# Unread matrix products ahead of TensorE's waits, later weight loads moved, and new orders at both ends of a two-layer decoder

### What is the reference?

```python
def reference(x, ctx_2048, mask_BxS2_ff1, ...):
    x = _layernorm(x + _L0_attn_ref(x, ...))             # 16 heads of 16, causal softmax
    x = _layernorm(x + _L0_xattn_ref(x, ctx_2048, ctx_2048))   # same, keys and values from ctx
    x = _layernorm(x + _L0_ffn_ref(x, ...))              # gate over 16 experts, mixed q, k, v, causal attention,
                                                         # output products of 16 experts
    x = _layernorm(x + _L1_attn_ref(x, ...))             # 16 query heads, 4 key/value heads
    x = _layernorm(x + _L1_xattn_ref(x, ctx_2048, ctx_2048, mask_BxS2_ff1, ...))  # linear attention, relu features
    x = _layernorm(x + _L1_ffn_ref(x, ...))              # gated 704-wide layer with 8 low-rank experts
    return x
```

### What does the change do?

Three things change together. First, TensorE issues products whose results nobody reads, into a bank that the next step overwrites anyway: before the steps named in a table (`IDLE_PE`), five of 256 columns ahead of the wait for the first group of probabilities of each attention of turn 0 and one of 384 columns ahead of each of the other three groups, and 13 of 128 columns at the very start (7 in the block that fills constants, 6 in the main block). Second, `late_weights` (the weights of attention in layer 1) is no longer issued with the context load of turn 1 but behind the first load of the gate weights. Third, the HEAD and TAIL tables of all engines are replaced by other orders with other banks; the repeating ORDER tables stay as they are. The semaphore `const_sb` gets one more count, for the first memset.

```diff
 FROM, TO = 7, 18
 HEAD_PE = """
-A0 q@0 | A0 v@1 | A0 k@4 | A0 sc0@6152 | A0 rT@6 | A0 pv0@7 | A0 pj@0 | A0 xT@4 | A0 sc1@0325 | A0 pv1@4 | A0 oT@6
-A1 v@2 | A1 q@3 | M0 xT@4 | M0 lg@6 | M0 wT@1 | A1 k@5 | A1 sc0@6501 | C0 k@3 | C0 v@4 | M0 e.0@7 | M0 e.1 | M0 e.2
-M0 e.3 | A1 rT@3 | A1 pv0@4 | A1 pj@5 | M0 e.4 | A1 xT@6 | M0 e.5 | A1 sc1@1506 | M0 e.6 | M0 e.7 | M0 qkT@4 | M0 s@2
-M0 pT@2 | M0 ao@2 | M0 o.0@2 | M0 o.1 | M0 o.2 | M0 o.3 | A1 pv1@0 | C0 fk@6154 | A1 oT@2 | A2 q@3 | C0 kv@0 | M1 xT@4
-M1 lg@4 | B0 xT@1 | B0 q@0 | M1 wT@2 | B0 v@4 | B0 k@7 | B0 sc@2507 | A2 v@1 | A2 k@3 | A2 sc0@7605
+A0 q@1 | A0 k@7 | A0 v@2 | A0 sc0@3521 | A0 rT@2 | A0 pv0@0 | A0 pj@2 | A0 xT@0 | A0 sc1@5716 | A0 pv1@0 | A0 oT@3
+A1 q@4 | A1 k@7 | A1 v@3 | M0 xT@0 | M0 lg@3 | A1 sc0@1034 | C0 k@5 | M0 wT@7 | C0 v@1 | M0 e.0@2 | M0 e.1 | M0 e.2
+A1 rT@0 | A1 pv0@7 | A1 pj@6 | M0 e.3 | A1 xT@5 | M0 e.4 | A1 sc1@6571 | M0 e.5 | M0 e.6 | M0 e.7 | M0 qkT@2 | M0 s@3
+M0 pT@2 | M0 ao@1 | C0 fk@3402 | M0 o.0@5 | M0 o.1 | M0 o.2 | M0 o.3 | A1 pv1@3 | A1 oT@0 | A2 q@5 | C0 kv@3 | M1 xT@5
+M1 lg@0 | B0 xT@5 | B0 q@0 | B0 v@6 | B0 k@4 | M1 wT@7 | B0 sc@5207 | A2 v@1 | A2 k@3 | A2 sc0@2375
 """
...
 F7 z
 """
 TAIL_PE = """
-M12 e.0@7 | M12 e.1 | M12 e.2 | M12 e.3 | M12 e.4 | B11 rT@0 | B11 pv@6 | M12 e.5 | M12 e.6 | B11 pj@0 | M12 e.7
...
+F13 h.5 | M15 wx.0 | M15 wx.1 | M15 wx.2 | M15 wx.3 | M15 wx.4 | F13 n | M15 wx.5 | M15 wx.6 | M15 wx.7 | B14 n3
+M15 wa.0 | M15 wa.1 | M15 wa.2 | M15 wa.3 | C15 vm | B14 xb | B14 n4 | M15 n | F14 h.0 | F14 h.1 | F14 h.2 | F14 h.3
 F14 h.4 | F14 h.5 | B15 n3 | B15 xb | B15 n4 | F14 n | F15 h.0 | F15 h.1 | F15 h.2 | F15 h.3 | F15 h.4 | F15 h.5
 F15 n
 """
 HEAD_SP = """
-A0 lq | A0 lc | A1 lq | A0 lx | A1 lc | A2 lq | A1 lx | M0 ws | M0 wb | A2 lc | A3 lq | A2 lx | C0 lm | C1 lm | M1 ws
-M1 wb | C2 lm | A3 lc | A4 lq | A3 lx | M2 ws | M2 wb | C3 lm | A4 lc
+A0 lq | C0 lm | A0 lc | A1 lq | A0 lx | A1 lc | A2 lq | A1 lx | M0 ws | M0 wb | A2 lc | A3 lq | A2 lx | C1 lm | M1 ws
+M1 wb | A3 lc | A4 lq | A3 lx | M2 ws | M2 wb | C2 lm | A4 lc | C3 lm
 """
 ORDER_SP = """
 A2 lq | A3 lx | M4 ws | M4 wb | F7 st | C3 lm | A2 lc
 """
 TAIL_SP = """
-F11 st | A15 lx | M14 ws | M14 wb | M15 ws | M15 wb | F12 st | C15 lm | F13 st | F14 st | F15 st
+A15 lx | F11 st | M14 ws | M14 wb | M15 ws | M15 wb | C15 lm | F12 st | F13 st | F14 st | F15 st
 """
+
+
+
+IDLE_PE = """
+A0 pj 1 | A0 xT 4 | M0 e.0 8 | A1 pj 1 | M0 pT 1 | M0 o.0 2 | A2 sc0 2 | M1 e.0 2 | F14 d.0 1 | B15 pj 1 | B15 fq 1
+B15 nd 1 | B15 pj4 3 | F15 xT 4
+"""
+IDLE_BANK = ((256, 256, 256, 256, 256), (384,))
+WARM_PRE, WARM_MAIN = 7, 6
 
 
 def entries(head, table, tail):
@@ -299,6 +308,12 @@
         bank_of = {(f"{stage} {step}", turn): [ps[int(b)] for b in banks]
                    for stage, turn, step, banks in entries(HEAD_PE, ORDER_PE, TAIL_PE) if banks}
 
+        idle_of = {}
+        for entry in IDLE_PE.replace("\n", "|").split("|"):
+            if entry.strip():
+                stage, step, n = entry.split()
+                idle_of[stage[0], int(stage[1:]), f"{stage[0]} {step}"] = int(n)
+
         def bank(step, n=0):
             return bank_of[step, stages[step[0]].turn][n]
 
@@ -422,7 +437,7 @@
 
             @pre.vector
             def _(dve):
-                nc.vector.memset(ones, 1.0)
+                nc.vector.memset(ones, 1.0).then_inc(const_sb, 1)
                 nc.vector.memset(neg_half[:, :], -0.5)
                 nc.vector.memset(neg_half16[:, :], -0.5)
                 nc.vector.memset(eps[:, :], LN_EPS)
@@ -431,6 +446,12 @@
                 nc.vector.memset(A.vc[:, :, :], 0.0)
                 nc.vector.memset(B.va[:, :, :, :], 0.0)
                 nc.vector.memset(C.vb[:, :, :], 1.0)
+
+            @pre.tensor
+            def _(pe):
+                pe.wait_ge(const_sb, 1)
+                for _ in range(WARM_PRE):
+                    nc.tensor.matmul(ps[7][:, 0:P], ones, ones, start=True, stop=True)
 
             @pre.scalar
             def _(act):
@@ -515,9 +536,6 @@
                     if A.turn:
                         sp.wait_ge(A.vc_sb, nth(A.vc_sb, 0))
                         load(A.cx[:, :], seq(ctx_in, A.turn), A.c_ld)
-                    if A.turn == 1:
-                        late_weights()
-
                 def a_quadrants():
                     if A.turn:
                         sp.wait_ge(A.xT0_sb, nth(A.xT0_sb, 0))
@@ -541,6 +559,7 @@
                     for g in range(G):
                         load(M.wbc[:, g, :], gate[G * g:G * g + G, :].rearrange("e t -> (e t)").unsqueeze(0).broadcast_to([P, BANK]), M.w_ld[g // 2])
                     if M.turn == 0:
+                        late_weights()
                         last_weights()
 
                 def c_tokmask():
@@ -579,6 +598,17 @@
                     taken[b.name] = (s, nth(s, n))
                     return b
 
+                def idle_products(stage, turn, step, part):
+
+                    name = ".".join([step] + [str(i) for i in part])
+                    n = idle_of.get((stage, turn, name), 0)
+                    if n:
+                        b = bank(name)
+                        if b.name in taken:
+                            pe.wait_ge(*taken[b.name])
+                        for _ in range(n):
+                            nc.tensor.matmul(b[:, 0:D], ident, wqkv0[:, 0, 0:D], start=True, stop=True)
+
                 def turned(b, src, done):
                     for c in range(KC):
                         mm = nc.tensor.transpose(b[:, c * P:(c + 1) * P], src[:, c * P:(c + 1) * P], ident)
@@ -614,8 +644,10 @@
                 def probs_turned_alone(S, step, k):
 
                     for g in range(G):
+                        b = opened(step, S.probT_sb, 2 * k + g // 2 + 1, g)
+                        for n in IDLE_BANK[1 if g else 0]:
+                            nc.tensor.matmul(b[:, 0:n], ident, wqkv0[:, 0, 0:n], start=True, stop=True)
                         pe.wait_ge(S.prob, nth(S.prob, G * k + g + 1))
-                        b = opened(step, S.probT_sb, 2 * k + g // 2 + 1, g)
                         for h in range(G):
                             mm = nc.tensor.transpose(b[:, h * P:(h + 1) * P], S.probs[:, g, h * P:(h + 1) * P], ident)
                         mm.then_inc(alone_ps, 1)
@@ -676,7 +708,7 @@
                     pe.wait_ge(A.probT_sb, nth(A.probT_sb, 2))
                     b = opened("A pv0", A.oT_sb, 1)
                     if A.turn == 0:
-                        pe.wait_ge(const_sb, 2)
+                        pe.wait_ge(const_sb, 3)
                         for c in range(KC):
                             nc.tensor.matmul(b[:, D:D + E0], ones, simsq[:, c, :], start=(c == 0), stop=(c == KC - 1))
                     values_summed(A, b, lambda c, g, par: A.va[:, 8 * c + 2 * g + par, :])
@@ -964,8 +996,11 @@
                     "F d": f_down,
                     "F z": f_down_lora,
                 }
+                for _ in range(WARM_MAIN):
+                    nc.tensor.matmul(ps[7][:, 0:P], ones, ones, start=True, stop=True)
                 for stage, turn, step, part in periods(HEAD_PE, ORDER_PE, TAIL_PE):
                     stages[stage].turn = turn
+                    idle_products(stage, turn, step, part)
                     steps[step](*part)
 
             @block.scalar
@@ -989,7 +1024,7 @@
                 def a_q():
                     act.wait_ge(A.q_ps, nth(A.q_ps, 1))
                     if A.turn == 0:
-                        act.wait_ge(const_sb, 1)
+                        act.wait_ge(const_sb, 2)
                     else:
                         act.wait_ge(A.y_sb, nth(A.y_sb, 0))
                     for m, (q, keep) in enumerate(((A.qe, even), (A.qo, odd))):
```

More of the change, by code:

```diff
@@ L84 @@
-B15 xT4@1 | B15 q4@0 | B15 fq@6573 | B15 nd@01 | F14 z | B15 pj4@1 | F15 xT@2 | F15 r@21 | F15 b.0@2 | F15 b.1@7
-F15 b.2@3 | F15 rT@2 | F15 b.3@0 | F15 b.4@2 | F15 l.0@4 | F15 b.5@3 | F15 l.1@5 | F15 l.2@1 | F15 l.3@4 | F15 l.4@6
-F15 d.0@75 | F15 d.1 | F15 d.2 | F15 l.5@1 | F15 d.3 | F15 d.4 | F15 d.5 | F15 z
+M12 e.0@7 | M12 e.1 | M12 e.2 | B11 rT@5 | M12 e.3 | M12 e.4 | B11 pv@0 | A13 rT@3 | B11 pj@6 | M12 e.5 | M12 e.6
+B11 xT4@5 | M12 e.7 | B11 q4@2 | A13 pv0@0 | B11 fq@2573 | M12 qkT@1 | A13 pj@0 | M12 s@3 | B11 nd@14 | M12 pT@5
@@ new lines @@
+M12 ao@3 | A13 xT@7 | A13 sc1@0523 | M12 o.0@7 | M12 o.1 | B11 pj4@2 | M12 o.2 | M12 o.3 | F11 xT@3 | C12 k@4
+C12 v@0 | F11 b.0@2 | C12 fk@3564 | F11 r@71 | F11 b.1@2 | F11 b.2@0 | C12 kv@6 | A13 pv1@5 | B12 xT@4 | A13 oT@3
+B12 q@7 | F11 rT@5 | B12 v@0 | B12 k@2 | A14 q@5 | F11 l.0@4 | F11 l.1@0 | F11 l.2@3 | F11 l.3@4 | B12 sc@2067
+M13 xT@1 | A14 v@3 | M13 lg@2 | F11 b.3@0 | F11 d.0@16 | F11 d.1 | F11 d.2 | F11 b.4@7 | F11 b.5@3 | M13 wT@0
+A14 k@2 | F11 l.4@3 | F11 l.5@4 | A14 sc0@7520 | C13 k@4 | C13 v@3 | F11 d.3 | F11 d.4 | F11 d.5 | M13 e.0@5 | M13 e.1
@@ new lines @@
```

(53 more changed lines are left out.)

76 lines of the change are left out of this document (40 added, 36 removed).

### What did one profiled run look like?

The page is one execution under the profiler, slowest core; times in us unless marked ns, Lnnn a source line. Parts: engine busy times, 40 slices in busy tenths (PEclk is TensorE's granted clock), DMA queues, the critical chain, the costliest instruction groups (busy, mean ns, idle before and its releaser), DMA issues.

```text
span 1280.4 us, 25619 instructions
## 1 busy us (share of the span) xinstructions
PE 1190.0 (93%) x9194; PEld 897.5 (70%) x9194; DVE 994.9 (78%) x2226; ACT 679.7 (53%) x2511; POOL 459.4 (36%) x581
## 2 busy tenths in 40 slices
PE   4688999999999999999999999999999999999967
...
PEclk8597999999999999999999999999999999999988
...
## 3 DMA queue, kind: packets, MB, share of 16 engines
...
## 4 chain that ended last, share of the span: by engine, by line
PE 74%; DVE 12%; ACT 9%; issue 3%; POOL 1%; DMA 1%; SPq 0%; DVEq 0%; ACTq 0%; POOLq 0%
PE ps L730 24%; PE ps L593 7%; ACT a_probs L982 7%; PE ps L599 6%; PE ps L887 5%; PE ps L897 5%; PE ps L912 4%; PE ps L628 3%; PE ps L609 3%; DVE probsT L1249 3%; PE ps L915 3%; PE ps L584 3%; PE ps L758 2%; PE ps L788 2%; DVE b_xT L1406 2%
## 5 line engine op out<-in xcount | busy, mean ns | idle before, releaser
L730 PE MATMUL ps<-wmoe,m_wx 128*128 128x384 f32 x1024 | 345.6, 492 | 5.1 <-issue 2.8
L730 PEld LDWEIGHTS ps<-wmoe,m_wx 128*128 128x128 f32 x1024 | 192.1, 192 | 132.7 <-issue 9.1
L982 ACT ACTIVATE a_probs<-a_probs,a_nmax 128x128 f32<-128x128 f32 x512 | 197.8, 388 | 63.4 <-DVE a_nmax L1229 63.4
L1158 POOL TENSOR_TENSOR m_wx<-m_wbc,m_xT 128x512 f32<-128x512 f32 x128 | 162.3, 1274 | 177.0 <-PE ps L730 137.9
L1249 DVE STREAM_TRANSPOSE probsT<-a_probs 32x512 f32<-32x512 f32 x300 | 210.3, 701 | 8.4 <-ACT a_probs L982 4.2
L1180 POOL TENSOR_TENSOR f_gu<-f_gu 128x384 f32<-128x384 f32 x96 | 93.6, 1000 | 115.2 <-ACT f_gu L1076 114.9
L758 PE MATMUL ps<-wmo,m_wbc 128*128 128x256 f32 x512 | 120.1, 389 | 1.8 <-POOL m_wbc L1165 1.8
L758 PEld LDWEIGHTS ps<-wmo,m_wbc 128*128 128x128 f32 x512 | 98.0, 194 | 17.1 <-issue 2.0
L1249 DVE STREAM_TRANSPOSE probsT<-b_probs 32x512 f32<-32x512 f32 x150 | 104.9, 699 | 2.1
L1127 POOL TENSOR_TENSOR a_ve<-a_mv,eps 128x1 f32<-128x1 f32 x32 | 6.2, 194 | 275.2 <-DVE a_mv L1215 275.2
L1017 ACT ACTIVATE m_qkv<-ps 128x128 f32<-128x128 f32 x16 | 4.4, 276 | 185.2 <-PE ps L730 185.2
...
## 6 DMA issues: line engine op xcount, KB each, us to landing
...
```

Source lines behind the costliest of these rows:

```text
L730: mm = nc.tensor.matmul(b[:, 0:3 * H0], M.wx[:, n % RING, j * P:(j + 1) * P], wmoe[:, c, G * g + j, :], start=(n == 0 and j == 0), stop=(n ...
L982: a = nc.scalar.activation(p, p, ACT.Exp, bias=S.nmax[:, 4 * j + n:4 * j + n + 1], accum_out=S.rsum[:, h:h + 1])
L1158: nc.gpsimd.tensor_tensor(M.wx[:, n % RING, :].rearrange("p (j t) -> p j t", j=G), M.wbc[:, g, :].rearrange("p (j t) -> p j t", j=G), M.xT ...
```

### How long did it take before?

| | before |
|---|---|
| median of 3 executions | 1282.14 us (1281.37 to 1284.77) |
| profiled execution, its own time | 1282.16 us |
| its span in the trace | 1280.4 us |
| granted TensorE clock, mean | 0.967 |
| TensorE busy | 1190.0 us (93%) |
| VectorE busy | 994.9 us (78%) |
| ScalarE busy | 679.7 us (53%) |
| GpSimd busy | 459.4 us (36%) |

### What did the forecast say?

Dependent chains at both ends, with TensorE's clock low, were taken to set the end around a saturated middle. Gains 1 + 6 + 2.7 + 1.5 + 4 + 2 - 1 = 16 us gave 1282 - 16 = 1266 us, between 1252 and 1279.

### What happened to the run time?

New time over old: 0.9906, so faster.

The kernel after the change takes 1270.35 us (median of 4, 1269.28 to 1271.87) against 1282.62 us (median of 4) for the kernel before: a ratio of 0.9906 with a 95% interval from 0.989 to 0.9922, or 12.3 us less. The profiled execution took 1269.28 us, its span is 1267.5 us. The mean granted clock rose from 0.967 to 0.988.

A forecast was written before the change was run, and what follows sets the result against it.

The forecast's parts named there:

- the held clock: Both ends: unread products fill TensorE's waits, so its granted clock stays up and the slowed steps shorten.
- 1 us of overrun: Head: unread products before the first probabilities may overrun by about 1 us if the clock is still low; subtracted.
- half-clock links of the chain: Both ends: dependent TensorE steps slowed by the low clock, nearly all at 1.2 GHz between 32 and 48 us.
- The held clock in the head: Head attention: second scores 0.95 us too long, about six more links some 0.9 us each, about 6 us.
- The output products of the experts: Head, expert layer 0: 10.03 us for 32, against 3.65 us for 16 late in the kernel; 2.7 us lost.
- The expert products: Head, ahead of the output products of expert layer 0: perhaps 1.5 us lost.
- The late weights: Head: moving them takes traffic from in front of the gate weights, probably the 2.78 us gap; 2 us gained.
- The new orders: Head and tail orders: counted as nothing, though they may give a little back.
- The held clock in the tail: Tail: value products 1.98 against 1.08 us; four or five links like it lose about 4 us.
- The way to the other side: Both ends: late unread products block ready ones, orders fit wrong durations; some 5 us longer, 1287 us; slower had chance 0.07.

### Why was the prediction right in its time and wrong in its sum?

**The main cause.** The gain of 12.3 us rests on the new orders of both ends, not on the held clock. With the new orders alone the kernel took 1276.3 us (6.4 us less than before); with the unread products and the moved weights but the old orders it took 1286.1 us, 3.5 us more than the kernel before. The other 5.9 us come from the two other edits as a pair, on top of the new orders: with only the late weights moved it took 1272.9 us, with only the unread products 1277.4 us, with both 1270.4 us. What joins them is the store of the gate weights, which leaves late either because the weights are late or because the queue is: GpSimd's first gated input started at 66.67 us with the new orders alone, at 65.82 us with the weights moved, at 64.70 us with the unread products, and at 59.93 us with both.

**The forecast** was 1266 us, from 1252 to 1279, and faster; 1270.35 us lies inside. It counted 16 us: about 14 us for the held clock net of 1 us of overrun, 2 us for the weights, nothing for the orders. That the total came within 4.4 us of the forecast is in good part luck, since the sum puts the gain in other places: 6.4 us came from the orders, which it had at nothing, and the unread products, which it had at about 14 us, brought 2.5 us as the last of the three edits and cost time in the old orders. The failed step is the one that added up half-clock links of the chain as if each microsecond taken out of a link arrived at the end, together with the sentence that the new orders count as nothing.

**The held clock in the head: right up to the next wait.** I counted 7 us for the attention links of the head. Two kernels that differ only in the unread products show about that much on the way to the first expert stage: its input came at 49.4 us with them and 54.8 us without (5.4 us). In the old kernel it came 4.8 us earlier too, with the granted clock of the first 64 us up from 0.73 to 0.92. But there the head ended as before (192.5 against 192.3 us), since the store of the gate weights left the queue at 58.92 us instead of 58.74 us. The 1 us of overrun that I took off for unread products ahead of the first probabilities was right: in the second attention the last group was ready at 41.92 us and TensorE turned it from 42.95 us. The head is not one chain that is made of TensorE's links: it is the later of two chains, TensorE's and the issuing queue's. The Trainium skill says of the clock, in "TensorE: Matmul & The Clock Gate", section "What's actually happening", that "the default state is throttled, and activity releases the throttle"; the trace agrees with the second half (the granted clock over the first 64 us goes from 0.76 to 0.95 when only unread products are added to the changed kernel), while the first half does not show in it: the granted clock reads 1.00 over the first 16 us with and without them. A higher clock is not yet time.

**The output products of the experts: right in size.** I counted 2.7 us; they went from 10.03 to 6.91 us, 3.1 us less, of which the unread products make 2.3 us (9.16 us in the kernel after without them). The expert products, for which I counted 1.5 us, took 7.98 us for the first 24 records against 9.71 us without the unread products, 1.7 us less.

**The late weights: right that the move pays, wrong in how, and too small.** I read 2 us from the 2.78 us gap ahead of the expert products and blamed traffic. That gap remained (2.20 us); what moved is when it ends, 6.0 us earlier (61.30 against 67.34 us). The 17 late loads held SyncE's queue for some 13 us, and the small store of the gate weights had to wait behind them. The move is worth 7.0 us when the gate weights are ready early (1277.4 to 1270.4 us). When they are not, the medians differ by 3.4 us (1276.3 to 1272.9 us), but that is little above the scatter, and the traces show only 0.9 us at the first gated input and 1.3 us at the end of the head. The queue's own time line would have shown it in the kernel before: there the weights were ready at 56.19 us and the store left at 58.74 us. Traffic may have a share besides, which no run separates: from the store's leaving to the issue of the load that needs it 3.26 us passed in the kernel before, 1.38 us in the kernel after, and 1.74 to 1.86 us in the other three kernels with the late weights ahead.

**The new orders: not nothing, but 6.4 us alone, and the condition for the rest.** In the head they put the keys and scores of sequence 1 ahead of the gate weights' transposition (TensorE idles 0.53 us there instead of 2.79 + 2.11 us) and the token mask ahead of the large weights. In the old order the moved weights pushed that mask back and TensorE waited 3.67 us for it, and 8 unread products held back a ready expert step by 3.5 us (59.72 to 63.17 us); with the mask's load early and these 8 left out the kernel fell from 1286.1 to 1281.3 us. In the tail the new order alone gives 3.4 us (130.4 to 127.0 us, one trace each). There the kernel before had TensorE wait 3.70 us for GpSimd's product of the gated layer, with the transpositions of the last attention standing behind that step. The probabilities were ready by 1222.34 us and turned only from 1228.51 us. TensorE before, and in the kernel with the new orders and moved weights but no unread products, where the four groups of transpositions (L620, then L650) come first:

```profile
1226.01 0.70 PE L912 MATMUL ps<-f_gu,wad 128*128 128x256 f32 x2 [3.70 <-POOL f_gu L1180]
...
1228.51 3.01 PE L620 MATMUL ps<-cst,b_probs 128*128 128x128 f32 x16
```

```profile
1218.93 1.47 PE L650 MATMUL ps<-cst,b_probs 128*128 128x128 f32 x12
1222.17 0.66 PE L650 MATMUL ps<-cst,b_probs 128*128 128x128 f32 x4 [1.76 <-ACT f_gu L1104]
```

**The held clock in the tail: wrong.** I counted 4 us from half-clock links there, going by the last value products at 1.98 us. That link shortened with the new orders alone, to 1.12 us (1.49 us with the late weights moved as well), and was 1.05 us with all three edits; with the unread products alone it stayed at 1.98 us. The kernel with the new orders alone:

```profile
1236.75 1.12 PE ps L883 x32
```

The tail with the unread products is 0.5 to 0.8 us longer than without them in the new orders and 2.2 us or more in the old ones. The reason is unread products ahead of probabilities that are already there: with them the transpositions of the last attention took from 1215.27 to 1221.12 us, 5.9 us, against 3.7 us without (1218.93 to 1222.66 us, a wait of 1.76 us in it). The first group had been ready since 1210.1 us. From the end of the transpositions to the end of the span it is 46.4 us with them and 48.3 us without, so the links behind give back 2 us, no more than this costs.

```profile
1215.27 2.32 PE L649 MATMUL ps<-wqkv,cst 128*128 128x256 f32 x10
1217.43 0.60 PE L652 MATMUL ps<-cst,b_probs 128*128 128x128 f32 x4
1217.87 0.81 PE L649 MATMUL ps<-wqkv,cst 128*128 128x384 f32 x2
```

(This is TensorE in the kernel after; ScalarE's last step for the first group:)

```profile
1209.73 0.39 ACT L1017 ACTIVATE b_probs<-b_probs,b_nmax 128x128 f32<-128x128 f32 x1
```

**The way to the other side** was named: unread products in front of ready ones, 1287 us. In the head of the kernel after it did not happen, since TensorE still waits 2.20 us behind the 8 products ahead of the expert step; in its tail it did, as just shown. With the old orders the kernel took 1286.1 us. That this is near 1287 us is chance: the unread products in front of a ready step cost 3.5 us there, but the late mask and a longer tail are in it too.

**What stays open.** The late weights moved alone, with neither of the other edits, was not run, so of the eight possible combinations seven are measured. The middle, whose tables are the same, differs by up to 3.5 us between traces (957.2 to 960.7 us), one trace each, without a cause that I can show; of the 5.9 us by which the unread products shorten the head of the changed kernel, 2.5 us arrives in the medians, and the tail explains only 0.8 us of what is missing. The steps of 2.5 and 3.4 us between medians rest on 4 to 11 executions each, with overlapping ranges (1269.28 to 1271.87, 1271.24 to 1279.43 and 1272.24 to 1280.7 us). How the gain of the new orders splits between head and tail and between single moves was not tested by runs, nor were the early mask and the 8 products told apart.
